# Adding the second scan's Gelu outputs by an accumulating transfer instead of GpSimd

## The diff under test

For the second scan of a chunk, the addition of `g2` onto `g` becomes a transfer from SBUF to SBUF that GpSimd issues and that adds as it writes. Its end is counted by 16 in a semaphore for each half, and the waits of ScalarE (for `g2` to be free and for the sum to be complete) count by these.

```diff
@@ -238,7 +238,8 @@
-        seeded, y_done, gelu_ready, added = sem("seeded"), sem("y_done"), sem("gelu_ready"), sem("added")
+        seeded, y_done, gelu_ready = sem("seeded"), sem("y_done"), sem("gelu_ready")
+        added = [sem(f"added_{e}") for e in range(2)]
@@ -672,7 +673,7 @@  gelu(n, e)
                     if SECOND[s]:
-                        act.wait_ge(added, 2 * (SECOND[s] - 1) + e + 1)
+                        act.wait_ge(added[e], 16 * SECOND[s])
                     dst = g2[:, e, :, :]
@@ -680,7 +681,8 @@
             def summed(pair):
                 f, e = divmod(pair, 2)
                 key = FEEDS[f][0:2]
-                act.wait_ge(added, 2 * SECOND[SECOND_OF[key]] + 2)
+                for e_added in added:
+                    act.wait_ge(e_added, 16 * (SECOND[SECOND_OF[key]] + 1))
                 return g[:, G_SLOT[key], :, W * e:W * e + W]
@@ -938,7 +940,7 @@  add(n, e)
                     pool.wait_ge(x_added[G_SLOT[s[0:2]]][e], 16 * k)
-                    nc.gpsimd.tensor_tensor(total, total, g2[:, e, :, :], ALU.add).then_inc(added, 1)
+                    nc.gpsimd.dma_start(total, g2[:, e, :, :], accum_op=ALU.add).then_inc(added[e], 16)
```

## The program it belongs to

```python
def _s5(x, ...):                      # one direction, state size P = 128
    Bu = x.astype(jnp.complex64) @ B_bar.T
    _, xs = jax.lax.associative_scan(_bin_op, (La, Bu), axis=1)
    ys = jnp.real(xs @ C_tilde.T) + D * x
    return jax.nn.gelu(ys, approximate=False)

# x: (4, 2048, 512) float32
y_f = _s5(x, ...fwd...)
y_b = _s5(jnp.flip(x, axis=1), ...bwd...)
x = _layernorm(x + y_f + jnp.flip(y_b, axis=1), axis=-1)
w_ternary = ste_quantize(weight)      # 512 x 512
x = _layernorm(x + jnp.einsum('bsi,oi->bso', x, w_ternary * scale), axis=-1)
```

## Baseline

| | |
|---|---|
| median of 3 runs | 534.69 us (534.18 to 535.37) |
| profiled execution | 533.13 us, span 530.9 us |
| TensorE busy | 508.7 us (96%) |
| VectorE busy | 416.8 us (79%) |
| ScalarE busy | 410.2 us (77%) |
| GpSimd busy | 384.2 us (72%) |
| of it the addition in L941 | 77.8 us, 32 times, 2433 ns each |
| of it issuing the additions of x, L936 | 29.0 us, 32 times, 906 ns each |
| software DMA queue | 16.78 MB, 18.0% of 16 engines |
| hardware DMA queue | 68.17 MB, 37.1% of 16 engines |
| 120 to 440 us: TensorE busy | 317.3 of 320 us |
| 120 to 440 us: GpSimd busy | 231.2 of 320 us (72%) |

### One profiled run, no edit

How to read it: one execution, slowest core, us unless ns; L and a number is a source line. 1 busy time by engine, 2 the same in 40 slices (tenths; PEclk the granted TensorE clock), 3 DMA queues, 4 the chain that set the end, 5 groups by cost and what they waited for, 6 DMA issues and landing times.

```text
span 530.9 us, 7107 instructions
## 1 busy us (share of the span) xinstructions
PE 508.7 (96%) x2322; PEld 411.9 (78%) x2322; DVE 416.8 (79%) x679; ACT 410.2 (77%) x668; POOL 384.2 (72%) x265
## 2 busy tenths in 40 slices
PE   7999998989999999999999999999999999899995
PEld 5587776768878888788887888878887888677783
DVE  8999989895796777974879477988579488787675
ACT  3756486598888797888879888897888878788872
POOL 7998366668957676876865688586876746599973
PEclk9999999999999999999999999999999999999999
DMA  8425959755439547364555846476443657531233
GB/s 268 206 81 161 201 117 249 224 123 158 143 93 271 165 155 220 115 191 112 195 163 152 252 119 189 124 211 185 159 159 86 161 150 238 158 120 40 81 119 120
DMA packets 24437, 85.41 MB, mean 161 GB/s; under 512 B 2896, under 2 KB 3920, under 8 KB 20304
## 3 DMA queue, kind: packets, MB, share of 16 engines
q1 hardware_dynamic: 19792, 68.17, 37.1%
q0 software_dynamic: 4608, 16.78, 18.0%
HBM read 68.16 MB, written 16.78 MB: 160 GB/s over the span
## 4 chain that ended last, share of the span: by engine, by line
PE 70%; ACT 10%; DVE 7%; POOL 5%; issue 5%; DMA 3%; SPq 0%; ACTq 0%; POOLq 0%; DVEq 0%
PE pu L419 13%; PE py L445 8%; PE py L447 8%; PE py L453 8%; PE pf L491 7%; PE pu L425 7%; PE pf L486 7%; PE pf L473 3%; DMA x_b<-x_dram 3%; PE pu L409 3%; ACT st_hi L624 3%; ACT g L678 2%; POOL st_lo L912 2%; DVE pu L1114 2%; POOL s_lo L926 2%
## 5 line engine op out<-in xcount | busy, mean ns | idle before, releaser
L445 PE MATMUL py<-st_hi,ct_hi 128*128 128x512 f32 x256 | 103.0, 402 | 8.4 <-ACT py L653 8.3
L941 POOL TENSOR_TENSOR g<-g 128x1024 f32<-128x1024 f32 x32 | 77.8, 2433 | 36.7 <-ACT g L678 36.7
L447 PE MATMUL py<-st_hi,ct_lo 128*128 128x512 f32 x256 | 99.9, 390 | 0.0
L1084 DVE TENSOR_TENSOR prod<-pu,tab 128x1024 f32<-128x1024 f32 x30 | 36.7, 1224 | 72.2 <-PE pu L425 71.1
L912 POOL TENSOR_TENSOR st_lo<-st,st_hi 128x1024 fp32r<-128x1024 f32 x32 | 77.3, 2416 | 19.5 <-ACT st_hi L624 19.5
L926 POOL TENSOR_TENSOR s_lo<-g,s_hi 128x1024 fp32r<-128x1024 f32 x32 | 76.9, 2402 | 17.1 <-ACT s_hi L699 17.1
L653 ACT ACTIVATE py<-x_b,d_sb 128x512 f32<-128x512 f32 x124 | 80.8, 683 | 8.5 <-DMA x_b<-x_dram 2.6
L678 ACT ACTIVATE g<-py 128x1024 f32<-128x1024 f32 x64 | 65.2, 1018 | 21.4 <-PE py L453 21.4
L453 PE MATMUL py<-st_lo,ct_hi 128*128 128x512 f32 x256 | 68.7, 390 | 0.4 <-POOL st_lo L912 0.4
L902 POOL TENSOR_TENSOR x_lo<-x_a,x_hi 128x1024 fp32r<-128x1024 f32 x24 | 57.6, 2402 | 11.9 <-ACT x_hi L618 11.9
L445 PEld LDWEIGHTS py<-st_hi,ct_hi 128*128 128x128 f32 x256 | 48.1, 188 | 22.2 <-issue 12.8
(11 more groups left out here) (164 smaller groups left out, 1032.9 us busy)
## 6 DMA issues: line engine op xcount, KB each, us to landing
x_b<-x_dram SPq DMA_DIRECT2D x29, 1024.0 KB, 5.7
g<-x_dram POOLq DMA_DIRECT2D x32, 512.0 KB, 7.9
out_dram<-res SPq DMA_DIRECT2D x64, 256.0 KB, 2.0
x_a<-x_dram SPq DMA_DIRECT2D x28, 512.0 KB, 4.1
x_b<-x_dram SPq DMA_DIRECT2D x4, 512.0 KB, 8.0
g<-ct_dram SPq DMA_DIRECT2D x1, 1024.0 KB, 8.8
g<-wt_dram SPq DMA_DIRECT2D x1, 1024.0 KB, 11.4
x_a<-x_dram SPq DMA_DIRECT2D x1, 1024.0 KB, 7.9
```

Of the source, the lines that this page charges most:

```text
L445: nc.tensor.matmul(py[:, k, :], ct_hi[:, 2 * d + c, P * h:P * h + P], st_hi[:, c, :], start=False, stop=False, skip_group_check=True)
L447: nc.tensor.matmul(py[:, k, :], ct_lo[:, 2 * d + c, P * h:P * h + P], st_hi[:, c, :], start=False, stop=False, skip_group_check=True)
L941: nc.gpsimd.tensor_tensor(total, total, g2[:, e, :, :], ALU.add).then_inc(added, 1)
```

## Expected

TensorE was taken to bound 120 to 440 us, then a chain of scans, ScalarE and GpSimd. Middle 2, early 1 and end 9 make 12 us, less idle time 11 us: 545.5 us, range 539 to 552.

## Measured

New time over old: 1.0296, so slower.

The changed kernel takes 550.08 us (median of 4 runs, 547.9 to 550.84) against 534.65 us before: 15.4 us longer, ratio 1.0296, 95% interval 1.0273 to 1.032.

A forecast was written before the change was run, and what follows sets the result against it.

The forecast's parts named there:

- the last chain: From about 460 us, scans, ScalarE and GpSimd form one chain TensorE waits for; three delays there add about 9 us.
- the early place: The tight place at 107 us, where a later landing of the sum was to cost about 1 us.
- GpSimd's saved time is off the path: Whole kernel: some 48 us of GpSimd busy time goes, nearly none of it on the path.
- eight tight places: Between 120 and 440 us: transfers land slightly late for ScalarE's read, 0 to 0.5 us each, about 2 us together.
- the 7.9 us assumed: Median landing time after issue of a 512 KB adding transfer, assumed the same for an SBUF source; 6.0 us near the end.
- The place at 446 us: Not singled out in the prediction; one of the eight or so tight places, at 0 to 0.5 us.
- the three stalls: Near the end: sum late for ScalarE 3.5 us, Gelu waiting for its source buffer 2.8 us, next step about 2.7 us.
- Traffic as such: Rival named in the experiments, not the prediction: extra traffic costs the time all along the kernel; no chance given.

## Looking back

### Why the prediction was right, and where its terms were off

The forecast was 545.5 us, 10.8 us longer, from a range of 539 to 552; measured were 550.08 us, 15.4 us longer. The direction, the mechanism and the range held, but none of the places cost what was put down for it: one was far too small (0 to 0.5 us, measured 5.6), the early one too small (1 us, measured 3.0), the last chain too large (9 us, measured 5.9). That these partly cancel is luck.

- **Main cause.** A sum that GpSimd finished 2.4 us after starting now lands 4.4 to 11.4 us after its issue, and ScalarE, on whose order TensorE's work hangs, waits for it in a few places. With additions put back on GpSimd for only the six scans (of 16) whose transfers were waited for, or would have been but for TensorE's half clock, and the other ten left as transfers, the kernel took 536.41 us against 533.21 us before: 3.2 us instead of 15.4 us. Those 3.2 us stand where the early place had left them (3.25 us behind at 138 us, 3.41 us at the last read of a sum).
- **"GpSimd's saved time is off the path": right.** Its busy time fell from 384.2 to 334.3 us and the kernel got no shorter. From 120 to 440 us TensorE had been busy for 317.3 of 320 us all along.
- **The middle, "0 to 0.5 us at each of eight tight places, 2 us together": the sum right by luck, the picture wrong.** After the early place only three reads of a sum were tight in the kernel before: they came 7.0, 7.0 and 6.1 us after the last half's addition began, the others 7.8 us or more. So even by the 7.9 us assumed, the others had next to nothing to lose, and with landings of 5.4 to 6.4 us where the slack was 7.8 to 8.6 us they lost nothing. The two places with 7.0 us cost 1.0 and 1.1 us, with landings of 9.7 us. Each showed a wait of 2.7 us, of which later idle time took back more than half.
- **The place at 446 us: the badly mis-sized term.** It was counted among the eight, at 0 to 0.5 us, with the median landing, though ScalarE read this sum 6.1 us after the addition began, which the 7.9 us assumed already missed by 1.8 us. It cost 5.6 us. Its transfer goes out within 0.5 us of two 1 MB loads of x and landed after 11.4 us, with a wait of 5.34 us. With only this scan's two halves added by GpSimd again the kernel took 542.66 us, 8.3 us over its kernel before instead of 15.4. With one of the two loads held back instead, the same transfer landed after 9.2 us, and the wait was 3.16 us; what the other load and the two stores of 256 KB issued 1.1 us earlier add was not tested. A median was used where the landing depends on what else is issued at that moment, and the list of issues around 440 us was there to be read. The Trainium skill (Trainium Kernel Development and Optimization, Key Constraints) says that transfers issued from SyncE, ScalarE and GpSimd all run on the same 16 DMA engines and interleave; by that rule, the trace agrees: a load issued from the SyncE queue delays one issued by GpSimd.
- **The early place, 1 us forecast: 3.0 us measured, and by another way.** No wait for a sum stood there. The transfer that went out at 93 us ran beside a 1 MB load of x issued at 90.7 us, which landed after 10.9 us (9.7 before); ScalarE waited 2.14 us for it (0.72 us before), TensorE sat idle for 2.36 us instead of 0.94, and its clock then stood at 0.72 of full speed in the mean from 114 to 120 us (1.00 before). Of the 3.0 us, 1.4 had come in by 111 us, ahead of the slow clock, and 1.6 by 125 us, over it. The kernel before with 32 transfers of 512 KB added, and its additions kept, showed the same: a wait of 1.98 us, the clock at 0.72 and 1.95 us behind at 123 us.
- **The last chain, 9 us forecast: 5.9 us measured.** Two of the three stalls came nearly as told: 3.47 us before the read of the sum (3.5 forecast) and 1.97 us at a Gelu that needs its buffer (2.7 forecast). In place of the second, a Gelu's wait for its buffer, stood TensorE at half clock, which delayed that Gelu until the buffer was free anyway. The three landings that mattered there also took 4.4 to 5.0 us instead of 6.0 us, and 1.2 us were given back after the last stall. With the last four scans' additions back on GpSimd the kernel took 545.21 us, 10.8 us over before, and lost nothing more from scan 29 on.
- **Traffic as such was no term of the sum, rightly for the middle:** with 32 extra transfers of 512 KB, from SBUF to DRAM, that nobody waits for, the middle of the kernel fell back by 0.1 us in 350 us.

The terms add up to the trace: 3.0 + 1.0 + 1.1 + 5.6 + 5.9, less the 0.7 us by which it was ahead at 98 us, is 15.9 us, and the last read of a sum is 15.98 us late.

### What to carry to other kernels

An accumulating transfer in place of an addition trades engine time for latency: find, for each use, the slack between the issue and the first reader, and compare it with the landing at that place, not with the median, since here a large load or two issued in the same microsecond, beside two small stores, went with 9.0 to 11.4 us instead of 6.4. Where the source buffer is written again soon, the same comparison holds for the writer. Such transfers can be kept where slack is ample and the engine's addition used in the few places where it is not; here, though, even that was 0.4% slower than no transfer at all, as the engine relieved was not the limit. The 3.2 us left stand at the early place, whose additions had stayed transfers; whether putting them back too brings the kernel level with the one before was not run.

### What the runs showed that had not been expected

- A 512 KB transfer from SBUF added onto SBUF landed after 4.4 us at best and 6.4 us in the median, after 9.0 to 9.7 us beside one 1 MB load issued less than 0.1 us ahead, and after 11.4 us beside two; two stores of 256 KB had gone out 1.1 us ahead in these cases. A load issued 1.3 us later went with 6.3 to 6.4 us in four cases, yet one issued 1.1 us later with 9.4 us.
- TensorE's clock fell to half after two short idle gaps close together: 1.70 us and 1.53 us before 485.97 and 488.59 us, then 0.50 from 488 to 492 us. With 7 matmuls put into the first gap and a landing that came later, gaps of 1.38 and 1.53 us were left, and the clock stayed at 1.00; at another place gaps of 0.28 and 2.52 us were left after such filling, and it fell all the same, to 0.50 from 462 to 464 us. Which gaps it takes, these runs do not show. The Trainium skill (TensorE: Matmul & The Clock Gate, Part 1: The HAM clock gate) says that the engine gets 1.2 or 2.4 GHz by how busy it was shortly before; by that rule, the trace agrees, as the clock stayed up here once the 7 matmuls stood in the gap. Yet that brought next to no time, because the slow stretch (2.44 us lost) had covered a wait of about its own length (1.95 us): two delays seen one after the other in a trace need not both be won back by removing one.
- The kernels with transfers on the path vary more from run to run: 540.38 to 546.79 us with one scan put back, against 534.0 to 534.87 us of the kernel before on the same chip. (In a later series there the kernel before spread from 532.43 to 535.5 us.)
